# A one-column iota of GpSimd between the gathers of passes 2 and 3 in a four-layer graph network

### What does this kernel compute?

```python
def gcn_layer(x, row, col, w, W, b, n):
    x = x @ W
    deg = jax.ops.segment_sum(w, col, num_segments=n)
    dinv = jnp.where(deg > 0, jax.lax.rsqrt(deg), jnp.zeros((), x.dtype))
    norm = dinv[row] * w * dinv[col]
    out = jax.ops.segment_sum(norm[:, None] * x[row], col, num_segments=n)
    return out + b
...
x = _layernorm(x + _L0_gnn_ref(...)); x = _layernorm(x + _L1_gnn_ref(...))
x = _layernorm(x + _L2_gnn_ref(...)); x = _layernorm(x + _L3_gnn_ref(...))   # L2: two gcn_layer
```

### What does the change do?

After each gather of passes 2 and 3 GpSimd writes one column of a new tile by an iota that raises a semaphore. Before the next gather it waits until that semaphore has counted every iota issued so far. Pass 1 and pass 4 issue none.

```diff
+        spacer = sb("spacer", [P, 1])
...
+            spaces = [0]
+
+            def space():
+
+                e.iota(spacer[:, :], [[0, 1]], base=0, channel_multiplier=0, allow_small_or_imprecise_dtypes=True).then_inc(s_sp, 1)
+                spaces[0] += 1
+
+            def spaced():
+
+                w.wait_ge(s_sp, spaces[0])
...
                 for k in range(chunks_of(p)):
                     slot, _ = gather_of(pass_gather(p, k))
                     slot_free(w, pass_gather(p, k))
+                    spaced()
                     e.indirect_dma_start(G[slot][:, 0:D], None, TAB[p][0:N, :],
                                          bass.IndirectOffsetOnAxis(ap=idx[:, block_of(p, k), k % NC:k % NC + 1], axis=0)).then_inc(s_g[slot], 16)
+                    if p > 1:
+                        space()
```

More of the change, by code:

```diff
@@ L1035, in program @@
         s_mm, s_nt, s_st, s_wn, s_tot = sem("s_mm"), sem("s_nt"), sem("s_st"), sem("s_wn"), sem("s_tot")
-        s_rw, s_ng, s_tw = sem("s_rw"), sem("s_ng"), sem("s_tw")
+        s_rw, s_ng, s_tw, s_sp = sem("s_rw"), sem("s_ng"), sem("s_tw"), sem("s_sp")
         s_dg, s_ds, s_sqd, s_ex, s_sq, s_nm, s_hid = (sem(n_) for n_ in ("s_dg", "s_ds", "s_sqd", "s_ex", "s_sq", "s_nm", "s_hid"))
```

### What does the profiler show before the change?

How to read it: one execution, slowest core, us unless ns; L and a number is a source line. 1 busy time by engine, 2 the same in 40 slices (tenths; PEclk the granted TensorE clock), 3 DMA queues, 4 the chain that set the end, 5 groups by cost and what they waited for, 6 DMA issues and landing times.

```text
span 3191.1 us, 58999 instructions
## 1 busy us (share of the span) xinstructions
PE 3009.4 (94%) x18573; PEld 2472.8 (77%) x18573; DVE 2469.3 (77%) x9776; ACT 1749.6 (55%) x4617; POOL 2242.0 (70%) x2251
## 2 busy tenths in 40 slices
PE   6888998998999998799999999999999999999998
PEld 5766776777777776678888888888888887777786
DVE  6869999999999998468777777466667675777776
ACT  3656767767777776434444444344444444555544
POOL 6737777777777777467777777577777774677774
PEclk9989999999999999899999999999999999999999
DMA  6346877777777778767777677677777777666664
GB/s 203 115 147 212 244 228 220 246 227 231 244 231 231 241 232 260 228 209 212 216 218 213 213 215 215 196 218 221 227 224 227 224 224 262 204 218 220 203 230 138
DMA packets 329912, 693.25 MB, mean 217 GB/s; under 512 B 64598, under 2 KB 169500, under 8 KB 328698
## 3 DMA queue, kind: packets, MB, share of 16 engines
q1 hardware_dynamic: 215102, 392.17, 37.2%
q0 software_dynamic: 105680, 289.13, 31.8%
q10 hardware_dynamic: 8812, 8.11, 0.8%
HBM read 511.23 MB, written 177.95 MB: 216 GB/s over the span
## 4 chain that ended last, share of the span: by engine, by line
PE 71%; DVE 16%; DMA 7%; ACT 2%; POOL 2%; issue 2%; SPq 0%; ACTq 0%; DVEq 0%
PE PS L2575 28%; PE PS L2680 9%; PE PS L2625 6%; PE PS L2623 6%; DMA Gs<-T,idx 4%; PE PS L2526 3%; PE PS L2365 3%; DVE soh L1856 3%; PE PS L2366 3%; PE PS L2665 2%; PE PS L2499 2%; DVE M L1665 2%; PE PS L2553 2%; DVE S L1840 1%; DVE doh L1854 1%
## 5 line engine op out<-in xcount | busy, mean ns | idle before, releaser
L2754 POOL DMA_INDIRECT Gs<-T,idx x1782 | 1791.0, 1005 | 654.3 <-issue 247.8
L2575 PE MATMUL PS<-H,aw 128*128 128x256 f32 x4312 | 1098.9, 382 | 6.8 <-DMA aw<-AW 6.2
L2575 PEld LDWEIGHTS PS<-H,aw 128*128 128x128 f32 x4312 | 809.6, 191 | 122.4 <-issue 7.0
L2153 ACT ACTIVATE R<-Gs,wD 128x256 fp32r<-128x256 f32 x972 | 487.2, 507 | 697.5 <-PE PS L2625 401.2
L1676 DVE SCALAR_TENSOR_TENSOR R<-Gs,wD,R 128x256 fp32r<-128x256 f32 x972 | 470.9, 484 | 376.1 <-ACT R L2153 371.4
L2625 PE MATMUL PS<-R,Mr 128*128 128x512 f32 x972 | 561.5, 579 | 7.6 <-DVE R L1676 7.5
L2623 PE MATMUL PS<-Gs,M 128*128 128x257 f32 x1620 | 526.2, 409 | 29.9 <-DMA Gs<-T,idx 28.4
L2768 POOL DMA_INDIRECT G<-T,idx x312 | 324.0, 1038 | 170.5 <-DVE R L1994 52.1
L2680 PE MATMUL PS<-HH,cr 128*128 128x512 f32 x1617 | 430.6, 394 | 3.1 <-DVE cr L1945 2.8
L2680 PEld LDWEIGHTS PS<-HH,cr 128*128 128x128 f32 x1617 | 303.6, 188 | 73.2 <-DVE cr L1945 4.1
L2623 PEld LDWEIGHTS PS<-Gs,M 128*128 128x128 f32 x1620 | 268.9, 195 | 59.0 <-DMA Gs<-T,idx 25.0
(11 more groups left out here) (337 smaller groups left out, 4617.5 us busy)
## 6 DMA issues: line engine op xcount, KB each, us to landing
aw<-AW SPq DMA_DIRECT2D x308, 448.0 KB, 3.6
AW<-awp SPq DMA_DIRECT2D x264, 256.0 KB
AT<-atp SPq DMA_DIRECT2D x392, 128.0 KB
br<-AT SPq DMA_DIRECT2D x56, 896.0 KB, 5.3
Gs<-T,idx POOLq DMA_INDIRECT x1782
AT<-atf SPq DMA_DIRECT2D x49, 256.0 KB
T<-H SPq DMA_DIRECT2D x96, 128.0 KB
cr<-AT SPq DMA_DIRECT2D x7, 1024.0 KB, 5.1
```

What stands on the lines that cost most here:

```text
L2153: e.activation(R[at_][:, 0:D], G[slot][:, 0:D], ACT.Copy, scale=wD[:, k // NC, k % NC:k % NC + 1]).then_inc(s_rw, 1)
L2575: ins = e.matmul(ps, aw[n_ % NAW][:, s_ % 7, :], rows_in(p)[:, s_, :], start=s_ == 0, stop=s_ == NBK - 1)
L2754: e.indirect_dma_start(G[slot][:, 0:D], None, TAB[p][0:N, :], bass.IndirectOffsetOnAxis(ap=idx[:, block_of(p, k), k % NC:k % NC + 1], axis ...
```

### What were the times without the change?

| | before |
|---|---|
| median of three runs | 3185.32 us (3183.26 to 3188.04) |
| the profiled execution: its own time, its span | 3192.95 us, 3191.1 us |
| PE busy | 3009.4 us, 94% of the span |
| DVE busy | 2469.3 us, 77% |
| POOL busy | 2242.0 us, 70% |
| ACT busy | 1749.6 us, 55% |
| gathers of L2754 | 1782 of 1005 ns on average |

### Did it help?

The kernel now needs 18.1% more time.

| | before | after |
|---|---|---|
| median | 3183.64 us (8 runs) | 3759.93 us (8 runs, 3757.22 to 3768.15) |
| ratio | | 1.1814 (95% interval 1.1802 to 1.1827) |
| span of the profiled execution | 3191.1 us | 3762.2 us |
| first gather of pass 2, last gather of pass 3 | 1352.81, 2664.68 us | 1344.49, 3239.14 us |
| PE busy, share of the span | 94% | 85% |

The kernel is 576 us slower. The stretch from the first gather of pass 2 to the last of pass 3 grew from 1311.9 to 1894.7 us, by 583 us: the whole difference lies there, and it is 0.60 us for each of 972 gathers.

What follows compares the result with a forecast made beforehand. GpSimd's gather pace was taken as the bound in passes 2 and 3: 1.49 against 1.30 us, 185 us over 972 gathers, less 14 us slack, about 170 us; 3185 + 170 = 3355 us, between 3225 and 3490 us.

Steps and rivals of the forecast that it cites:

- no slack in pass 3 and 14 us in pass 2: GpSimd's gathers keep nearly TensorE's pace: no slack in pass 3, some 0.03 us a gather, 14 us in all, in pass 2.
- an iota would take 0.12 us and start 0.02 us after the gather: On GpSimd in passes 2 and 3, each one-column iota adds 0.02 us before it and 0.12 us of work.
- a gather would take 1.00 us: On GpSimd in passes 2 and 3, the gather's own work stays 1.00 us of a new step of 1.49 us.
- The slow start of 1.2 us: If each gather after an iota starts slowly, like one of 1.20 us, up to 0.2 us comes on top, towards 3500 us.
- I take the full 0.30 us again after the iota and estimate 0.05 us for the semaphore: From iota's end to next gather on GpSimd, passes 2 and 3: 0.35 us, the usual gap plus the semaphore.
- The floor of the gap between gathers: On GpSimd, about 0.30 us idle lies ahead of a gather even when it waits for nothing; 0.305 us in pass 3.
- The way named for no slowdown: Gap after the iota stays 0.17 us despite the wait; step 1.31 us, time about 3185 us; chance of no change 0.06.

### Why was the prediction wrong: the way and the place were right, the gap after the iota was half of what it became?

The main cause of the 576 us is that the wait for the one-column iota became a separate instruction on GpSimd's queue, ahead of the gather (the indirect DMA that GpSimd issues). The gather had one condition before (its slot is free) and now has two; the first in the program stayed in the gather's instruction, the second, the one for the iota that has only just been issued, did not. From the record of that wait, 0.03 us after the iota's end, it took 0.70 us until the gather began. With the two waits only swapped, so that the gather carried the iota's and the separate wait was the one for the slot, met long before, this was 0.21 us and the kernel took 3329.84 us instead of 3759.93.

Point by point:

- That TensorE and GpSimd run at nearly one pace in passes 2 and 3, with no slack in pass 3 and 14 us in pass 2, fits what was measured: with iotas that nothing waits for, which lengthen the shortest step from one gather to the next from 1.25 to 1.28 us, the kernel already lost 25 us. In the changed kernel the stretch of the two passes grew by 583 us of 1312, the rest of the kernel hardly changed, and TensorE's busy share fell from 94% to 85%.
- That an iota would take 0.12 us and start 0.02 us after the gather held nearly: 0.157 us on average and 0.01 us. With the 972 iotas kept and all but nine of the waits taken away the kernel took 3204.29 us, 25 us more than before: the iota runs in the time in which GpSimd would have stood still between two gathers.
- That a gather would take 1.00 us held: 0.99 us. The slow start of 1.2 us, which the prediction allowed for in its upper bound, did not come.
- The step that failed: "I take the full 0.30 us again after the iota and estimate 0.05 us for the semaphore". This term, 0.35 us from the iota's end to the gather, measured 0.75 us on most gathers and 0.79 us on average. The 0.44 us by which the average was too small, times 972, are 428 us; the forecast of 3355 us missed by 405. The floor of the gap between gathers was taken from gathers with one condition each, and it was carried over to a gather with two, where the executed program has a second instruction in between. The trace of the kernel before held a hint of the right size: ahead of the first gather of pass 3 a separate wait lasted from 2015.12 to 2032.38 us, and the gather began at 2033.08, 0.70 us after it. The profile puts this start down to a transfer that landed 0.39 us before, so it was no clean case; but with the iotas kept and all but nine waits gone, eight gaps within the passes were 0.75 us beside 0.16 us everywhere around them.
- For a wait that rides on the gather the term was a little too large: 0.27 us, and the whole kernel took 3328.73 us (slot wait moved onto the iota) or 3329.84 us (waits swapped). The prediction describes these kernels, and not the one that was made.
- The way named for no slowdown, a gap of 0.17 us in spite of the wait, needs a wait that is met early: with each gather waiting for the iota before the last the gap was 0.16 us and the time 3192.4 us, although the 972 wait instructions were there. With the last iota waited for at every gather, no run came under a usual gap of 0.27 us.

By the runs the loss splits into about 25 us for the iotas, 128 us for a true wait on each of them (3329.84 less 3176.41, less the 25), and 423 us (the rest of 576) for the late wait being an instruction of its own. The plain difference of the two times, 3759.93 less 3329.84, is 430 us; the kernel before took 3183.64 us beside the one and 3176.41 us beside the other.

Two statements of the Trainium skill bear on this. Perfetto Trace Analysis, "Identifying Dependency Chains", says that instructions that wait on several engines may have EventSemaphore instructions put ahead of them for the further conditions; the trace agrees, with 973 of them where there were 5. The Trainium skill, Perfetto Trace Analysis, "Sequencer-only Instruction (DRAIN, etc)" and "DMA Instruction — SWDGE (GPSIMD)", draws a difference: an instruction that only the sequencer runs holds it until its wait is over, and the next is fetched after that, whereas a gather is pushed into a wait queue and the sequencer goes on.

That a late wait in an instruction of its own leaves the gather 0.70 us behind it is shown; what fills these 0.70 us is not. Fetching and decoding the gather would be one reading, but behind a separate wait that had long been met the gather began only 0.11 us (each gather waiting for the iota before the last) or 0.21 us (waits swapped) after the wait's record. These records too stood just behind the iota, by 0.03 and 0.04 us, although their conditions had been met at least 1 us earlier, so the place of a record does not tell when its condition was met. No record lies in the gap, and the mechanism stays open.

### What carries over to other kernels?

Count the conditions of the instruction that sets the pace. Here a second one became an instruction of its own, and as that was the one met last, the gather began 0.70 us behind it. Put the condition that comes late where it rides on the instruction (here: first in the program, seen in the records' operands), or let the instruction ahead carry the other; the swap was worth some 430 of 576 us. Before carrying a gap over from rows, see whether those instructions have the same waits, and in the same place. Not every extra wait instruction is to be feared: with some 970 of them, each met long before, the kernel took 3192.4 us with the iotas and 3183.06 us without, one run each.

### What did the runs show of the hardware that had not been expected?

- From the end of a waited-for iota to the next gather: 0.27 us if the gather carries the wait, 0.75 us if a wait instruction does; 0.16 us without a wait, and 0.30 us from gather to gather. These are the usual gaps. A short instruction between two gathers is nearly free (0.01 + 0.15 + 0.16 us against 0.30 us).
- Where each gather waits for the iota just before it, every eighth gather starts about 0.3 us later still: 1.04 instead of 0.75 us in the changed kernel, 0.60 instead of 0.27 us with the waits swapped or the slot wait moved. With iotas and no wait, and in the kernel before, the gap does not show it. The cause is open: nothing in the traces names it, and no run varied it. Over some 120 gathers it is 35 to 40 us.
- Wait instructions on a count reached at the start of the kernel, 969 of them, left the time at 3183.06 us (one run) and the gap between gathers at 0.30 us. They stand under the line of their own call, L2718, and not under the helper's, where the other waits are counted.
- TensorE was busy for all of 1400 to 2000 us before, at a granted clock of 1.00, its full level of 2.4 GHz. In the changed kernel it waited for chunks, was busy for 476 of the 600 us, and its granted clock fell 17 times for a few us to the lower level, 1.2 GHz, 72 us in all; the average was 0.94, and the dense matmuls of 128x256 took 402 ns instead of 382. This did not set the time: every slot was free at least 5.3 us before its gather began.
